# Grouped-query attention stage: three PSUM banks of scores and one of contexts, scores first in TensorE's slot

**Trace summary.** How to read it: one execution, slowest core, us unless ns; L and a number is a source line. 1 busy time by engine, 2 the same in 40 slices (tenths; PEclk the granted TensorE clock), 3 DMA queues, 4 the chain that set the end, 5 groups by cost and what they waited for, 6 DMA issues and landing times. The chain is left out here.

```text
span 1765.1 us, 37123 instructions
## 1 busy us (share of the span) xinstructions
PE 1511.4 (86%) x11072; PEld 1277.4 (72%) x11072; DVE 1319.6 (75%) x4152; ACT 1057.5 (60%) x3201; POOL 692.1 (39%) x643
## 2 busy tenths in 40 slices
PE   3699899978898888885499999999489989889986
PEld 3577777766777777763399999998467777667764
DVE  4788889978788888883766666665367887888786
ACT  2566666766566666662533433333278777878784
POOL 2444444534444444441100000000256565656674
PEclk9799999989999999987699999999689999999999
DMA  6422222343322333321400000000422312222220
GB/s 204 120 66 73 71 72 75 87 145 85 98 70 80 84 83 87 87 57 50 159 1 1 1 0 0 0 0 1 130 67 69 85 47 73 76 66 65 78 58 25
DMA packets 120205, 118.87 MB, mean 67 GB/s; under 512 B 25824, under 2 KB 100448, under 8 KB 120032
## 3 DMA queue, kind: packets, MB, share of 16 engines
q1 hardware_dynamic: 119264, 115.25, 23.5%
q0 software_dynamic: 768, 1.57, 0.3%
HBM read 40.19 MB, written 4.19 MB: 25 GB/s over the span
## 5 line engine op out<-in xcount | busy, mean ns | idle before, releaser
L502 POOL TENSOR_TENSOR prob<-prob,inv 128x512 f32<-128x512 f32 x256 | 286.5, 1119 | 418.0 <-DVE inv L844 418.0
L1282 POOL TENSOR_TENSOR gqa_prob<-gqa_prob,gqa_inv 128x512 f32<-128x512 f32 x256 | 271.8, 1073 | 203.0 <-DVE gqa_inv L1655 202.3
L564 ACT ACTIVATE prob<-prob,neg_max 128x256 f32<-128x256 f32 x512 | 256.0, 503 | 148.1 <-DVE neg_max L861 147.6
L1337 ACT ACTIVATE gqa_prob<-gqa_prob,gqa_neg_max 128x256 f32<-128x256 f32 x512 | 254.7, 501 | 57.0 <-DVE gqa_neg_max L1664 56.7
L861 DVE CUSTOM_DVE_ANT_0 prob<-prob,offset 128x256 f32<-128x256 f32 x512 | 227.5, 481 | 46.5 <-DVE prob L852 46.0
L1664 DVE CUSTOM_DVE_ANT_0 gqa_prob<-bank,gqa_masks 128x256 f32<-128x256 f32 x512 | 194.2, 415 | 33.0 <-PE bank L1433 29.7
L557 ACT ACTIVATE prob_t<-bank 128x512 f32<-128x512 f32 x256 | 150.0, 586 | 91.4 <-PE bank L663 91.3
L1858 ACT ACTIVATE mlp_ring<-bank,mlp_b_col 128x256 f32<-128x256 f32 x128 | 60.8, 475 | 209.8 <-DVE mlp_hid_lo L1949 119.9
L92 PE MATMUL bank<-xt_hi,w_hi 128*128 128x256 f32 x512 | 151.8, 296 | 40.0 <-DVE xt_lo L817 32.3
L852 DVE TENSOR_TENSOR prob<-bank,masks 128x512 f32<-128x512 f32 x256 | 173.2, 677 | 16.4 <-PE bank L653 10.8
L663 PE MATMUL bank<-ident,prob 128*128 128x128 f32 x1024 | 163.7, 285 | 22.8 <-POOL prob L502 15.5
(11 more groups left out here) (143 smaller groups left out, 4153.7 us busy)
## 6 DMA issues: line engine op xcount, KB each, us to landing
k_stack<-part_hi SPq DMA_DIRECT2D x256, 64.0 KB, 2.0
q_stack<-part_hi SPq DMA_DIRECT2D x240, 64.0 KB, 2.0
k_stack<-part_lo SPq DMA_DIRECT2D x128, 64.0 KB, 2.0
mlp_ring<-in_L_xattn_w SPq DMA_DIRECT2D x32, 256.0 KB, 4.1
gqa_q_stack<-gqa_part_hi SPq DMA_DIRECT2D x128, 64.0 KB, 2.0
q_stack<-part_lo SPq DMA_DIRECT2D x120, 64.0 KB, 2.0
x<-in_x SPq DMA_DIRECT2D x8, 512.0 KB, 7.6
xn<-in_ctx SPq DMA_DIRECT2D x16, 256.0 KB, 3.2
```

Of the source, the lines that this page charges most:

```text
L502: nc.gpsimd.tensor_tensor(pr, pr, inv[:, u % PROBS, :].rearrange("p (t a) -> p t a", a=1) .broadcast_to([P, TOK, TOKENS]), ALU.mult).then_ ...
L564: ins = nc.scalar.activation(pr, pr, ACT.Exp, bias=neg_max[:, u % PROBS, h:h + 1], scale=-1.0, accum_out=sums[:, u % PROBS, h:h + 1])
L1282: nc.gpsimd.tensor_tensor(pr, pr, inv[:, u % PROBS, :].rearrange("p (t a) -> p t a", a=1) .broadcast_to([P, TOK, TOKENS]), ALU.mult).then_ ...
L1337: ins = nc.scalar.activation(pr, pr, ACT.Exp, bias=neg_max[:, u % PROBS, h:h + 1], scale=-1.0, accum_out=sums[:, u % PROBS, h:h + 1])
```

**Old kernel.**

| | before |
|---|---|
| time, median of 3 runs | 1768.05 us (1764.29 to 1770.0) |
| profiled execution, own time | 1766.94 us |
| its span in the trace | 1765.1 us |
| TensorE matmul / VectorE / ScalarE / GpSimd busy | 86% / 75% / 60% / 39% |
| mean granted TensorE clock | 0.936 of full |

**Reference program.**

```python
q = (x @ Wq + bq).reshape(b, l, KVH, GROUPS, HD).transpose(0, 2, 3, 1, 4)
k = (ctx @ Wk + bk).reshape(b, s, KVH, HD).transpose(0, 2, 1, 3)
v = (ctx @ Wv + bv).reshape(b, s, KVH, HD).transpose(0, 2, 1, 3)
scores = einsum('bkgld,bksd->bkgls', q, k) * scale + mask
attn = softmax(scores, axis=-1)
out = einsum('bkgls,bksd->bkgld', attn, v)      # -> (b, l, 512)
y = layernorm(out @ Wo + bo + x) * gamma + beta
```

**Change tried.** The bank that held every second group's contexts becomes a third bank of scores; the units of a batch go through the three banks in turn, the last two units to the second and third, so that the next batch begins with the first again. All context groups share one bank, each group's first product waits for the split of the group before, the product of the third quad moves from slot 18 to slot 20, and the split of the first group from slot 19 to slot 18. In TensorE's slot the scores of the next unit come first, before the transpose and the product with the values.

```diff
-    score_bank, pt_bank = banks[0:2], banks[2:4]
-    ctx_bank, proj_bank = [banks[4], banks[7]], banks[5:7]
+    score_banks, pt_bank = [banks[0], banks[1], banks[7]], banks[2:4]
+    ctx_bank, proj_bank = banks[4], banks[5:7]
+    BANK_OF = [u % 3 for u in range(NU - 2)] + [1, 2]
+    PV_SLOTS = [LAG + QUAD * (q + 1) + 1 for q in range(NQ)]
+    PV_SLOTS[2] += 2
+
+    def score_bank(u):
+        return score_banks[BANK_OF[u]]
+
+    def last_in_bank(u):
+
+        return next(n for n in range(u - 1, u - 1 - NU, -1) if BANK_OF[n % NU] == BANK_OF[u])
...
-        out_slots, out_at, ctx_slots = (14, 15, 16, 17), 6, (19, 23, 31, 39)
+        out_slots, out_at, ctx_slots = (14, 15, 16, 17), 6, (18, 23, 31, 39)
...
         def scores(u, b):
             h = head_of(u)
-            wait(pe, s.masked if multiply else s.maxed, at(b, NU, u - 1))
+            wait(pe, s.masked if multiply else s.maxed, at(b, NU, last_in_bank(u) + 1))
...
         def times_values(q, b):
...
             if q % QPG == 0:
-                wait(pe, s.ctx_split, at(b, GROUPS, g - 1))
+                wait(pe, s.ctx_split, at(b, GROUPS, g))
...
             for t in range(NU if attend else TAIL):
-                for u, ub in unit_at(t, LAG, b, attend, finish):
-                    turn(u, ub)
-                for q in range(NQ):
-                    for qb in in_slot(t, LAG + QUAD * (q + 1) + 1, b, attend, finish):
-                        times_values(q, qb)
-
                 if attend and t + 1 < NU:
                     scores(t + 1, b)
                 elif attend and project:
                     scores(0, nxt(b))
+                for u, ub in unit_at(t, LAG, b, attend, finish):
+                    turn(u, ub)
+                for q in range(NQ):
+                    for qb in in_slot(t, PV_SLOTS[q], b, attend, finish):
+                        times_values(q, qb)
```

More of the change, by code:

```diff
@@ L1343, in context_high @@
             wait(act, s.out_done, at(b, TOK))
-            nc.scalar.activation(ctx_hi[:, g, :], ctx_bank[g % 2][:, 0:TOKENS], ACT.Copy).then_inc(s.ctx_high, 1)
+            nc.scalar.activation(ctx_hi[:, g, :], ctx_bank[:, 0:TOKENS], ACT.Copy).then_inc(s.ctx_high, 1)
         def step(b, attend, project, finish):
@@ L1432, in scores @@
             for t in range(TOK):
-                ins = nc.tensor.matmul(score_bank[u % 2][:, t * TOKENS:(t + 1) * TOKENS],
+                ins = nc.tensor.matmul(score_bank(u)[:, t * TOKENS:(t + 1) * TOKENS],
                                        q_stack[:, q_group, t * P:(t + 1) * P], k_stack[:, b[1] % stack_bufs, k_group, :],
@@ L1465, in times_values @@
                         v = value[:, b[1] % 2, kt, h * HD:(h + 1) * HD]
-                    ins = nc.tensor.matmul(ctx_bank[g % 2][32 * i:32 * i + 32, 0:TOKENS], v, prob_t[:, u % (2 * QUAD), kt, :],
+                    ins = nc.tensor.matmul(ctx_bank[32 * i:32 * i + 32, 0:TOKENS], v, prob_t[:, u % (2 * QUAD), kt, :],
                                            start=first and kt == 0, stop=last and kt == TOK - 1)
@@ L1662, in mask_and_max @@
             for h in range(TOK):
-                src = prob[:, t % PROBS, h, :] if multiply else score_bank[t % 2][:, h * TOKENS:(h + 1) * TOKENS]
+                src = prob[:, t % PROBS, h, :] if multiply else score_bank(t)[:, h * TOKENS:(h + 1) * TOKENS]
                 ins = nc.vector.tensor_tensor_reduce(out=prob[:, t % PROBS, h, :], in0=src, in1=offset[:, buf, h, :],
@@ L1677, in context_low @@
             dve.wait_ge(s.ctx_high, at(b, GROUPS, g + 1))
-            nc.vector.tensor_tensor(ctx_lo[:, g, :], ctx_bank[g % 2][:, 0:TOKENS], ctx_hi[:, g, :].bitcast(F32),
+            nc.vector.tensor_tensor(ctx_lo[:, g, :], ctx_bank[:, 0:TOKENS], ctx_hi[:, g, :].bitcast(F32),
                                     ALU.subtract).then_inc(s.ctx_split, 1)
@@ L1706, in step @@
                     if multiply:
-                        nc.vector.tensor_tensor(prob[:, t % PROBS, :, :].rearrange("p t n -> p (t n)"), score_bank[t % 2][:, :],
+                        nc.vector.tensor_tensor(prob[:, t % PROBS, :, :].rearrange("p t n -> p (t n)"), score_bank(t)[:, :],
                                                 masks[:, b[1] % mask_bufs, :, :].rearrange("p t n -> p (t n)"),
```

**Forecast.** It took the grouped-query stage to be bound by two uneven streams, TensorE and VectorE, coupled too tightly, neither saturated. Of about 27 us of TensorE's bank waits two thirds, 18 us, would go: 1768 to 1750 us, range 1734 to 1765.

**Outcome.** New time over old: 1.0119, so slower.

The changed kernel takes 1788.91 us (median of 4 runs, 1784.71 to 1790.34), the kernel before in the same comparison 1767.39 us: a ratio of 1.0119, 95% interval 1.0095 to 1.0143. It is 21.5 us slower; 18 us faster was forecast.

What follows compares the result with a forecast made beforehand.

Steps and rivals of the forecast that it cites:

- Both engines wait for each other, and neither is full: Grouped-query stage, last quarter of the span: of 50 us TensorE is busy 45 to 46.5, VectorE 42.6 to 43.
- a longer lead of TensorE: Grouped-query stage: with three banks of scores instead of two, TensorE may run a slot, about 1.76 us, further ahead.
- Scores first hand VectorE its input earlier: TensorE's slot: scores come before transpose and context matmuls; VectorE had stood 19.4 us for scores from 1340 to 1700 us.
- Two thirds of TensorE's wait for a bank go: Before score matmuls: 21.3 us in 360 us, about 27 us over 450 us; two thirds gone gains 18 us.
- The strongest way to slower: Transposes behind a score pair, about 0.5 us on each of VectorE's 38 waits, adds 19 us: 1787 us; slower: 0.10.
- The delayed product: Single context bank: product in slot 20 comes after the split of the bank's old contents in slot 18; little waiting expected.

**Why the prediction was wrong.**

It forecast 1750 us (1734 to 1765) and 1788.91 us were measured. The main cause of the 21.5 us is the order in TensorE's slot: with the transposes and products put back ahead of the scores, and all else of the change kept, the kernel took 1772.5 us, 16.4 us less, and VectorE's wait for transposes, which the change had raised from 21.0 to 37.7 us in 360 us, was 22.6 us; with the transpose alone put ahead of the scores it took 1771.3 us. The other 6 us come with the product of the third quad (four units) moved from slot 18 to slot 20: moved alone in the kernel before, it took 1774.3 us beside 1768.0.

- *Both engines wait for each other, and neither is full.* Right as a reading. The conclusion, that a longer lead of TensorE shortens the stage, was not.
- *Scores first hand VectorE its input earlier.* Right, and VectorE's wait for scores fell from 19.4 to 3.1 us in 360 us. But VectorE needs two things of each second slot, scores and a transpose to copy out, and what it gained on the first it paid on the second. Counted by VectorE's slots (from the maxima of one unit to those of the next), it gains 0.70 us in slot 10 and loses 0.77 in slot 12, gains 0.43 in slots 13 and 15 and loses 0.70 in slot 16, in the mean of six batches. At the end of the batch, in slots 27 to 31, 1.6 us are lost, 1.09 of them in slot 31.
- *Two thirds of TensorE's wait for a bank go, 27 us over the stage, and each that goes is time gained: 18 us.* This is the step that failed, and at both its halves. With the scores first the wait as a whole didn't go (21.3 and 21.0 us in 360 us): that in slots 4, 8 and 26 went, but that in slot 23 grew from 2.7 to 7.8 us over six batches (with the moved product and the old order it is 9.1), and some 4.6 us were new in slots 28 to 30. With the old order and three banks it did go, to 3.7 us, and the time was 1772.5 us beside 1773.2 with two banks: TensorE then waited 22.5 us (2.5 before) for VectorE to empty a bank of transposes. The wait was slack, not cost; taking it away passed it to the next buffer that VectorE has to free. In slots 10 to 17, where VectorE waits for TensorE's transposes, TensorE had no such wait to lose: in the kernel before, all its waits for a bank of scores lie in slots 0, 4, 8, 23, 24 and 26.
- *The strongest way to slower, the transposes behind a pair of score matmuls, 19 us and 1787 us.* This is what happened, but it had 0.10. Its price is near the 16.4 us that the order cost; that 1787 us lies so near the measured time is in part luck, since the 6 us of the moved product were not in it. Nor does it land as forecast, about 0.5 us on each of 38 waits. In slots 12 and 16 it is the pair, and no wait, that stands ahead of the transpose: TensorE doesn't stand still there. At the end of the batch the scores stand 0.40 us for their bank in the trace, with the transpose, the product and the values' projection behind them. A longer wait at the head goes with a higher price: with the order changed alone, in the kernel with two banks, the kernel took 1827.3 us, 60.8 us more than before, where the pair is the same and the wait for a bank 45.7 us in 360 us; but its granted clock was lower too (0.88 where it was 0.97), and how the 60.8 us divide is not shown. TensorE works through its matmuls in order, so transposes that are ready stand behind scores whose bank is not free. (The Trainium skill, "TensorE: Matmul & The Clock Gate", in "What happens when you issue a matmul", says that matmuls stay in program order and only weight loads are pulled ahead; the trace agrees at the end of the batch: the transpose behind the waiting scores starts at 1393.59 us, after theirs at 1393.25 us.)
- *The delayed product brings little waiting.* Right for the context bank: with one bank of contexts, its moved slots and two banks of scores the kernel took 1773.2 us, no more than with the moved product alone (1774.3). What was not looked at is what stands in the slots that the product was moved to. VectorE waits 0.4 us for a transpose in slot 22, and its next operation begins together with a GpSimd operation instead of ahead of it and takes 1.59 instead of 0.74 us, once in each of six batches. With the final normalisation one slot later that kernel took 1767.9 us, as much as the kernel before. By which way the product costs its 6 us stays open even so, since two other operations became longer then (1.16 and 0.97 us instead of 0.72 and 0.37).

What stays open: the clock's share. From 1330 to 1730 us the mean granted clock is 0.93 after and 0.97 before. It is part of the 3.03 us that slot 28 of batch 6 lost: shortly before, TensorE stood 1.29 and 0.80 us before scores, and from 1700 to 1710 us it was granted 0.50. It is not the whole: of the 15.0 us by which batches 1 to 6 are longer than with the old order put back, 10.5 us lie in slots in which both ran at the full clock. No run held the clock fixed.

**What to carry to other kernels.**

In an in-order stream, the operation that has to wait does not belong ahead of ones that are ready and that another engine waits for; ask of each consumer what it waits for next, not only for the operation that is moved up. A wait on the busier engine is worth its length only where that engine is the late one and the next buffer in the chain is free as well: before a bank is added, look in which slots the wait lies and which wait would follow, here the one for the two banks of transposes. And a piece of work moved by two slots meets other neighbours on every engine, so read the slots it goes to.

**What the runs showed of the hardware.**

A VectorE operation with two SBUF inputs that began with a GpSimd one (1568.47 and 1568.48 us) took 1.59 us instead of 0.74; when it began 0.35 us earlier, it took 0.74 us and GpSimd's took 1.30 instead of 1.04. With the normalisation one slot later, a VectorE operation on 128 x 2 values that began 0.10 us after a GpSimd one (1373.98 and 1373.88 us) took 0.97 us instead of 0.37. Where one of the two was clearly first, the other paid. (The Trainium skill, "SBUF — State Buffer", "SBUF: two separate sides", describes this as an exclusive lock on a port pair that the two engines share, held for a whole instruction. These numbers agree with it in kind; a full wait would give 1.78 and 1.43 us, an estimate from the times alone, where 1.59 and 1.30 were measured.)

TensorE's clock fell to the lower level of 1.2 GHz, at about 1699.0 us of the kernel after, behind a wait of 1.29 us for a bank of scores (1696.5 to 1697.8 us) and in the course of another of 0.80 us (1698.7 to 1699.5). By stretch:

```profile
1690.00:1695.00 5.00, 5.00 (x57) 3.67 (x51) 4.57 (x22) 4.42 (x17) 3.83 (x5) 1.00 0.01 2
1695.00:1700.00 5.00, 2.91 (x20) 2.42 (x20) 5.00 (x16) 3.13 (x13) 2.55 (x3) 0.90 0.12 31
1700.00:1705.00 5.00, 5.00 (x31) 3.18 (x29) 5.00 (x22) 3.42 (x13) 3.32 (x4) 0.50 0.31 79
1705.00:1710.00 5.00, 4.90 (x23) 4.50 (x22) 1.80 (x11) 2.44 (x10) 1.82 (x2) 0.50 0.29 72
```

TensorE is busy 2.91 of 5 us, then nearly full at half the clock for 10 us. The four transposes of a unit, 0.60 us at 1698.09, take 1.08 us at 1700.25, and the sixteen matmuls of a product with the values 1.94 us at 1701.26 where they took 1.07 at 1693.83. The two waits are not the order's alone: in slots 23 and 24, where they lie, TensorE waits 9.1 and 4.8 us over six batches with the old order, two banks of scores and the moved product as well (2.7 and 4.8 us in the kernel before).
